# A 3x3 sign convolution on eight cores, with the rows of x and of the result 128 bytes further apart in memory

**Profiler page.** How to read it: one execution, slowest core, us unless ns; L and a number is a source line. 1 busy time by engine, 2 the same in 40 slices (tenths; PEclk the granted TensorE clock), 3 DMA queues, 4 the chain that set the end, 5 groups by cost and what they waited for, 6 DMA issues and landing times.

```text
span 127.3 us, 1633 instructions; the slowest of 8 cores (125.2 to 127.3 us)
## 1 busy us (share of the span) xinstructions
PE 60.8 (48%) x622; PEld 37.2 (29%) x622; DVE 72.0 (57%) x97; ACT 61.8 (49%) x67; POOL 20.7 (16%) x51
## 2 busy tenths in 40 slices
PE   0001000000110000169789999999999999992000
PEld 0001000000110000145336556565666666661000
DVE  0031000009900009984659999999999999995000
ACT  4031000009700009964599999999999991000000
POOL 3000000000000000000038776633312321000000
PEclk9999999999999999999999999999999999999555
DMA  4999988979989969899203699999999999999971
GB/s 129 350 299 293 371 278 293 448 278 355 371 278 371 340 209 305 305 334 309 99 3 124 241 392 378 319 347 391 368 334 341 346 319 380 344 355 333 343 256 50
DMA packets 6343, 38.11 MB, mean 299 GB/s; under 512 B 704, under 2 KB 1600, under 8 KB 5440
## 3 DMA queue, kind: packets, MB, share of 16 engines
q1 hardware_dynamic: 6336, 38.01, 88.4%
HBM read 19.14 MB, written 18.87 MB: 299 GB/s over the span
## 4 chain that ended last, share of the span: by engine, by line
DVE 45%; DMA 36%; issue 3%; another core or an unknown queue 3%; ACT 2%; SPq 1%; DVEq 0%; PE 0%; POOL 0%
DMA matrix_and_image<-x_pieces 36%; DVE matrix_and_image L211 29%; DVE sums L178 10%; DVE win_b L201 6%; ACT win_b L237 2%; SPq L164 1%; DVEq L70 0%; PE psum L277 0%; POOL win_a L254 0%; ACT scaled_totals L227 0%; DVEq L197 0%
## 5 line engine op out<-in xcount | busy, mean ns | idle before, releaser
L303 PE MATMUL psum<-win_a,sign_weights 128*64 128x384 fp8e4 x288 | 49.0, 328 | 0.8 <-DVE win_b L201 0.5
L303 PE MATMUL psum<-win_b,sign_weights 128*64 128x384 fp8e4 x288 | 49.0, 328 | 0.0
L178 DVE TENSOR_REDUCE sums<-matrix_and_image 128x1 f32<-128x3072 f32 (+3 forms) x11 | 20.5, 1895 | 42.6 <-DMA matrix_and_image<-x_pieces 42.6
L211 DVE TENSOR_TENSOR matrix_and_image<-psum,matrix_and_image 128x768 f32<-128x768 f32 (+1 forms) x53 | 44.0, 864 | 0.0
L222 ACT ACTIVATE psum<-matrix_and_image 128x3072 f32<-128x3072 f32 (+3 forms) x11 | 17.3, 1571 | 42.3 <-DMA matrix_and_image<-x_pieces 41.9
L237 ACT ACTIVATE win_b<-matrix_and_image,minus_mean 128x1536 fp8e4<-128x1536 f32 (+2 forms) x29 | 37.4, 1346 | 0.0
L303 PEld LDWEIGHTS psum<-win_a,sign_weights 128*64 128x64 bf16 x288 | 29.5, 109 | 19.4 <-DVE win_b L201 6.3
L273 PE MATMUL psum<-sums,matrix_and_image 128*128 128x2 f32 x18 | 4.6, 323 | 53.0 <-DVE sums L178 53.0
L303 PEld LDWEIGHTS psum<-win_b,sign_weights 128*64 128x64 bf16 x288 | 29.5, 109 | 0.0
L255 POOL COPY win_a<-win_b 32x384 int32<-32x384 int32 (+3 forms) x29 | 13.6, 467 | 80.6 <-ACT win_b L237 79.9
L273 PEld LDWEIGHTS psum<-sums,matrix_and_image 128*128 128x128 f32 x18 | 4.4, 287 | 54.3 <-DVE sums L178 43.5
(11 more groups left out here) (13 smaller groups left out, 3.0 us busy)
## 6 DMA issues: line engine op xcount, KB each, us to landing
matrix_and_image<-x_pieces SPq DMA_DIRECT2D x2, 6144.0 KB, 36.6
out_rows<-matrix_and_image SPq DMA_DIRECT2D x18, 384.0 KB, 4.3
out_rows<-matrix_and_image SPq DMA_DIRECT2D x8, 768.0 KB, 6.6
out_rows<-matrix_and_image SPq DMA_DIRECT2D x3, 1536.0 KB, 9.6
matrix_and_image<-x_pieces SPq DMA_DIRECT2D x3, 768.0 KB, 54.5
matrix_and_image<-x_pieces SPq DMA_DIRECT2D x1, 1600.0 KB, 7.5
matrix_and_image<-x_pieces SPq DMA_DIRECT2D x1, 1536.0 KB, 50.4
out_rows<-matrix_and_image SPq DMA_DIRECT2D x4, 192.0 KB, 4.9
```

The lines of the kernel that those rows point to most:

```text
L178: nc.vector.tensor_reduce(total, part, AX.X, ALU.add).then_inc(dve_summed, 1)
L211: nc.vector.tensor_tensor(in_blocks[:, first:end], psum[:, bank:bank + end - first, 0:W], in_blocks[:, first:end], ALU.add).then_inc(added, 1)
L303: done = nc.tensor.matmul(psum[tile * TILE:(tile + 1) * TILE, k % BANKS, 0:W], sign_weights[:, at:at + TILE], window[:, start:start + W], ...
```

**Starting point.**

- times of three runs: 126.88, 127.80, 128.06 us
- median: 127.8 us
- span of the profiled execution: 127.3 us (cores: 125.2 to 127.3 us)
- busy: PE, DVE, ACT, POOL: 60.8, 72.0, 61.8, 20.7 us
- mean transfer rate over the span: 299 GB/s
- stores, us from issue to landing: 4.3 (384 KB) to 9.6 (1536 KB)

**Computes.**

```python
def _gn(v, G=16, eps=1e-5):            # groups of 2 channels
    ...
    return ((g - m) / jnp.sqrt(s + eps)).reshape(v.shape)
def ste_sign(t):
    return t + lax.stop_gradient(jnp.sign(t) - t)
def _L0_conv_ref(x, W):
    out = lax.conv_general_dilated(ste_sign(x), ste_sign(W), window_strides=(1, 1),
        padding=[(1, 1), (1, 1)], dimension_numbers=('NCHW', 'OIHW', 'NCHW'))
x = x + _L0_conv_ref(_gn(x), L0_conv_W)
```

**Change tried.** One constant is new, and 32 float32 words (128 bytes) are added to the unused end of each partition's row, of x and of the result. The pitch of x goes from 149,504 to 149,632 bytes and that of the result from 148,992 to 149,120 bytes. What each DMA moves on a partition, SBUF and all instructions of the engines stay.

```diff
+PAD = 32
...
-    pieces = [np.concatenate([same, image.reshape(128, BLOCKS * W), np.zeros((128, W), np.float32)], axis=1)
+    pieces = [np.concatenate([same, image.reshape(128, BLOCKS * W), np.zeros((128, W + PAD), np.float32)], axis=1)
               for image in xs]
...
-    o_out = nc.dram_tensor("out_rows", (128, BLOCKS * W + W), F32, kind="ExternalOutput").ap()
+    o_out = nc.dram_tensor("out_rows", (128, BLOCKS * W + W + PAD), F32, kind="ExternalOutput").ap()
```

**Estimate beforehand.** The prediction took DMA traffic to memory to bound the kernel, with bytes, packets and computing unchanged. It added 0.6 us for misaligned packets to 127.8 us, giving 128.4 us, with a range of 125.8 to 131.6 us.

**After the run.**

| | before | after |
|---|---|---|
| median of 20 runs each | 127.82 us | 128.95 us |
| lowest to highest | 126.43 to 129.18 | 127.33 to 130.23 |
| profiled execution, slowest core | 127.3 us | 125.7 us |
| profiled execution, mean of eight cores | 126.3 us | 124.4 us |

The account below looks back on a forecast made before the run.

Parts of the forecast that it names:

- upper bound: Loads and stores: every second packet touches one more 256-byte piece, 1.8 us for stores, 0.6 us for loads, 2.4 us.
- a quarter of it as likeliest: Loads and stores: extra pieces cost 0.6 us of the 2.4 us, since cost per packet hardly shows.
- The argument for the quarter: Loads in 12 KB packets run no faster than stores in 4 KB packets, so cost per packet hardly shows; 0.6 us.
- Within 1%: Whole kernel: time after the change stays within 1% of that before; chance 0.40.
- No change of note: Whole kernel: forecast of 127.8 + 0.6 = 128.4 us, judged no change of note.
- The two other sides: Whole kernel: faster, 125.2 us by better-spread loads, or slower, 132.0 us by 4% lost rate; over 1%: 0.24 and 0.36.
- A better spread: Loads: new pitch spreads 16 DMA engines better, 55.2 instead of 57.8 us, kernel 125.2 us; faster by over 1%: 0.24.
- A loss of 4% in both stretches: Loads and stores: misaligned reads and writes lose 4% of their rate, kernel 132.0 us; slower by over 1%: 0.36.

**Why the prediction was right, with one step too small.**

**The main cause.** The kernel became 0.76% slower (interval 0.5% to 1.02%, 0.97 us), and the runs put most of it down to rows of x and of the result that no longer start at their old alignment in memory. With the pitches of before and every row shifted by 128 bytes it took 0.78% more (0.43% to 1.14%); with every row shifted by 512 bytes, which keeps the alignment, it took the same (0.9999, interval 0.9963 to 1.0034). With a pitch of 1024 bytes more, rows aligned, it took the same (1.0000, interval 0.9964 to 1.0037); with 128 bytes more on top of that, 0.51% more (0.13% to 0.89%). One kernel doesn't fit: a pitch of 512 bytes more, rows aligned, cost 0.36% (0.05% to 0.66%). So a share of the new pitch in the 0.76% isn't excluded.

**What was named rightly.** The prediction said that the kernel is bound by its DMA traffic, that no byte or packet is added, and that a row beginning within a 256-byte piece makes its packets touch one piece more. The packets and bytes are equal to the digit (6336 packets, 38.01 MB). Of the packets of 3,072 bytes a share of 0.49 to 0.55 took 122 ns or less in all six kernels with aligned rows of the result, 0.44 to 0.48 in the three with half of them off, and 0.34 in the two with all of them off. The median, 122 to 124 ns in aligned kernels, was 126 ns when all were off. So alignment reaches the packets; that it does so by one more piece for each isn't shown.

The Trainium skill, page "DMA: Bandwidth & Descriptors", section "How a descriptor splits into AXI transactions", says that a transaction must start at a 256-byte boundary and that the bytes fetched before the start still cost beats of 32 bytes; it says so of reads. By that rule a packet of 3,072 bytes that starts 128 bytes into a piece takes 100 beats where an aligned one takes 96, an estimate of 121 x 100 / 96 = 126 ns. Its write side is what these packets have off. The trace agrees in direction and in the median of 126 ns, but not packet by packet: with every row of x and of the result off, 4,766 of the 19,456 packets still took 121 ns (9,155 before), and 869 stood at 131 ns (186 before).

**The term that was mis-sized.** The prediction took 256 bytes for every second packet as an upper bound, 2.4 us, and a quarter of it as likeliest, 0.6 us. The change measured 0.97 us (0.64 to 1.30), so 0.6 us lies just below the interval. The bound itself was counted too high, because 704 of the queue's packets carry under 512 bytes and no row of the image:

```profile
DMA packets 6343, 38.11 MB, mean 299 GB/s; under 512 B 704, under 2 KB 1600, under 8 KB 5440
```

The rows move in 4224 store packets and 1280 load packets, half of which are off: 2112 x 256 B at 346 GB/s and 640 x 256 B at 330 GB/s make 2.1 us instead of 2.4. The measured cost is nearly half of that and not a quarter.

The argument for the quarter was that loads in packets of 12 KB ran no faster than stores of 4 KB. It compared reads with writes, and so couldn't show that a packet's own cost is hidden. How the nanoseconds of the packets add up to 0.97 us isn't shown either. By the median, 2 to 4 ns more for each of 4224 store packets on 16 engines would be 0.5 to 1.1 us with all rows of the result off, an estimate; the result alone shifted cost 0.62 us (0.49%). But the mean of the 3,072-byte packets, 133.0 to 134.7 ns in the aligned kernels and 135.0 and 135.8 ns with all rows of the result off, was 133.5 ns after the change and 134.6 ns before it. In single executions the packets' durations don't account for the cost of the change.

**How far the forecast was borne out.** The forecast 128.4 us and its range of 125.8 to 131.6 held the measured 128.95 us, but a range of 2.0% down and 2.5% up would have held the time of every placement tried, none of which differed by more than 0.8%. "Within 1%" fits the ratio 1.0076, whose interval ends just above 1%. "No change of note" was too weak: the slowdown is clear of nothing.

**The two other sides didn't come.** A better spread, with loads at 346 instead of 330 GB/s and 125.2 us, didn't appear: loads ran at 327 GB/s after, and none of the nine other placements was faster than the kernel before beyond its interval. A loss of 4% in both stretches, put at 132.0 us (its own terms, 4% of 113.3 us, give 132.3), didn't appear either: stores ran at 346 GB/s before and 347 after. Both of these times lay outside the stated range, though faster and slower by over 1% had chances of 0.24 and 0.36.

**What stays open.** All rows off cost no more (0.78%) than the change's half of them (0.76%), where twice as much was expected. Either the new pitch has a share in the change, or the intervals, each about 0.3% wide to either side, hide the factor of two, or the cost doesn't grow in step with the rows that are off. For a share of the pitch speaks that 512 bytes more with all rows aligned cost 0.36%; against it, that 1024 bytes more cost nothing. How much the loads bear is open too: shifted alone, x cost 0.14% and the result 0.49% on the slowest core, but 0.3 us each on the mean of the cores. Whether the boundary is one of 256 bytes or of 512 wasn't tried; by the first, half of the changed rows are off, by the second three quarters. The share of short packets falls for the change and its like by a third of what it falls with all rows off (averages 0.514, 0.454 and 0.337), which is nearer to a half.

**What to carry to other kernels.**

Where DMA engines are busy nearly all the time, as here, it is worth trying to keep the start of each partition's row in memory at a multiple of 512 bytes: 128 bytes of padding cost this kernel 0.76%, padding of 1024 bytes nothing, though padding of 512 bytes cost 0.36%. An effect below 1% isn't in two single traces, whose own difference here was 1.6 us the wrong way; ask for many paired runs, and look in the trace for a quantity with thousands of samples, as the duration of packets of one size is. Such a quantity can show that an effect is there without giving its size in time. A shift by an amount that keeps the alignment is a good control: it tells whether the edit itself moves the time.

**What the runs showed of the hardware.**

Packets of one size had a hard lower edge here: of the 19,456 packets of 3,072 bytes in the kernel before, 9,155 took 121 ns and none under 119 ns. With every row of the result 128 bytes off, 4,766 took 121 ns (x shifted too) or 4,636 (x in its place), and a second small heap stood at 131 ns (869 and 920 packets against 186), 10 ns up. With half of the rows of the result off that heap wasn't there (213 packets after the change). The time of the kernel before, set by the slowest of eight cores, scatters by 2.7 us (126.43 to 129.18 us) from run to run of one program, more than any placement of the data moved it.
